# Idle matmuls on TensorE in the first two passes of an attention and expert layer

### Which function is being tuned?

```python
# attention: 16 heads of 8, blocks of 64 keys
q, k, v = split_heads(layernorm(x) @ qkv_w.T)
qb, kb = block_means(q), block_means(k)
c = einsum('bhmd,bhnd->bhmn', qb, kb) * SCALE
block_mask = (c >= top_1(c)) | eye(M)          # own block and the best one
probs = softmax(where(block_mask, q @ k.T * SCALE, -inf))
x = x + (probs @ v) @ proj_w.T + proj_b
# experts: 4 of them, 128 -> 512 -> 128, the best 2 of each token
logits = layernorm(x) @ wr + br
topk_vals, topk_idx = top_k(logits, 2)
gates = softmax(topk_vals)
y = gelu(xf @ w1 + b1) @ w2 + b2
c = gelu(b1) @ w2 + b2
out = sum over the chosen of gates * (y_sel - c_sel + c.sum(experts))
x = x + out
```

### What was edited?

A helper `keep_busy` issues matmuls of 384 float32r columns with 128 by 128 weights into the bank `y_ps`, after a wait until the bank has been read by all that used it so far. Nobody reads what they write. Sixteen stand between the transposes of the second sequence and the first scores. In the loop five stand behind `shift` in blocks 3 to 7 of the first pass and in blocks 0, 1, 5, 6 and 7 of the second: 50 in all. No other instruction is changed.

```diff
+            def keep_busy(times):
+
+                pe.wait_ge(bank_y.free, len(bank_y.at))
+                for _ in range(times):
+                    pe.matmul(y_ps[:, 0:3 * D], wqkvhi[:, 0:D], wqkvhi[:], start=True, stop=True)
...
             a_products(0)
             a_columns(1)
+            keep_busy(16)
             begin(0)
...
                     shift(b, m)
+                    if b == 0 and m >= 3 or b == 1 and m not in (2, 3, 4):
+                        keep_busy(5)
```

### Where does the old version spend its time?

How to read it: one execution, slowest core, us unless ns; L and a number is a source line. 1 busy time by engine, 2 the same in 40 slices (tenths; PEclk the granted TensorE clock), 3 DMA queues, 4 the chain that set the end, 5 groups by cost and what they waited for, 6 DMA issues and landing times.

```text
span 979.1 us, 24109 instructions
## 1 busy us (share of the span) xinstructions
PE 909.5 (93%) x9572; PEld 602.9 (62%) x9572; DVE 555.5 (57%) x1552; ACT 459.5 (47%) x740; POOL 182.8 (19%) x183
## 2 busy tenths in 40 slices
PE   2794999999999999999999999999999999999995
PEld 1463676665766666666666666666666666666662
DVE  7533636667474756657474755747475665736321
ACT  1321364463736355463736455373635446373640
POOL 5601011212102121211112121220212121210211
PEclk9965779999999999999999999999999999999998
DMA  7413060533515152442516143352615243350110
GB/s 206 126 49 83 13 203 25 144 105 99 151 55 171 32 162 83 127 122 76 174 27 189 40 143 102 105 146 63 165 29 166 79 138 102 82 157 2 56 54 14
DMA packets 96021, 99.50 MB, mean 102 GB/s; under 512 B 8968, under 2 KB 82704, under 8 KB 95888
## 3 DMA queue, kind: packets, MB, share of 16 engines
q1 hardware_dynamic: 93168, 85.19, 30.9%
q0 software_dynamic: 2544, 12.58, 4.0%
q10 hardware_dynamic: 192, 0.13, 0.1%
HBM read 48.20 MB, written 28.71 MB: 79 GB/s over the span
## 4 chain that ended last, share of the span: by engine, by line
PE 66%; DVE 17%; issue 8%; ACT 5%; SPq 1%; DMA 1%; POOL 1%; DVEq 0%; POOLq 0%; ACTq 0%
PE y_ps L400 15%; PE s_ps L309 8%; PE o_ps L343 5%; PE s_ps L332 5%; PE s_ps L258 5%; PE s_ps L260 5%; DVE rmax L649 5%; PE s_ps L259 5%; ACT hid L936 4%; PE v_ps L318 2%; PE a_ps L373 2%; PE o_ps L350 2%; PE a_ps L267 2%; DVE nmax L658 2%; SPq L1107 1%
## 5 line engine op out<-in xcount | busy, mean ns | idle before, releaser
L400 PE MATMUL y_ps<-hid,w2s 128*128 128x512 f32 x480 | 243.9, 609 | 0.0
L900 ACT ACTIVATE prob<-s_ps 128x1024 f32<-128x1024 f32 x128 | 131.1, 1025 | 222.1 <-PE s_ps L332 222.1
L649 DVE TRANSPOSE_TENSOR_REDUCE rmax<-s_ps 128x16 bf16<-128x512 f32 x256 | 167.3, 691 | 65.8 <-PE s_ps L309 65.5
L936 ACT ACTIVATE hid<-s_ps,b1s 128x512 f32<-128x512 f32 x256 | 171.4, 688 | 36.8 <-PE s_ps L260 36.5
L309 PE MATMUL s_ps<-qdiag,kv 64*128 64x512 f32 x768 | 138.4, 467 | 14.9 <-DMA kv<-kv_chosen 7.5
L309 PEld LDWEIGHTS s_ps<-qdiag,kv 64*128 64x128 f32 x768 | 86.8, 257 | 43.8 <-issue 14.7
L258 PE MATMUL s_ps<-xnhi,w1hi 128*128 128x512 f32 x256 | 112.2, 438 | 1.5
L658 DVE TENSOR_REDUCE nmax<-v_ps 16x64 bf16<-16x256 bf16 x128 | 52.4, 409 | 107.4 <-PE v_ps L325 106.8
L1036 POOL TENSOR_TENSOR yT<-yT,gate_cols 128x512 f32<-128x512 f32 x48 | 61.7, 1285 | 271.4 <-DVE gate_cols L745 271.0
L893 ACT COPY vaug<-v_ps 128x128 f32<-128x128 f32 x128 | 34.0, 266 | 156.6 <-PE v_ps L318 155.8
L332 PEld LDWEIGHTS s_ps<-nmax,hone 16*128 16x128 bf16 x2048 | 69.0, 95 | 54.9 <-issue 27.5
(11 more groups left out here) (146 smaller groups left out, 1095.7 us busy)
## 6 DMA issues: line engine op xcount, KB each, us to landing
gate_cols<-gates SPq DMA_DIRECT2D x64, 256.0 KB, 5.2
kv_table<-stage SPq DMA_DIRECT2D x16, 768.0 KB, 3.9
kv<-stage SPq DMA_DIRECT2D x16, 768.0 KB, 6.2
kv_chosen<-selected SPq DMA_DIRECT2D x15, 768.0 KB, 5.3
kv<-kv_chosen SPq DMA_DIRECT2D x15, 768.0 KB, 4.9
qdiag<-qpair SPq DMA_DIRECT2D x504, 16.0 KB
xs<-in_x SPq DMA_DIRECT2D x16, 256.0 KB, 4.4
out_x<-x SPq DMA_DIRECT2D x16, 256.0 KB, 4.7
```

Source lines behind the costliest of these rows:

```text
L400: ins = pe.matmul(dst[:], w2s[:, n, :], hid[:, n, :], start=(c == 0), stop=(c == C - 1))
L649: v.tensor_reduce(rmax[m % 2][:, half * 8:(half + 1) * 8, :], s_ps[m % 2][:, half * N:(half + 1) * N].rearrange("p (a c) -> p a c", c=32), ...
L900: act.activation(prob[m % 2][:].rearrange("p h s -> p (h s)"), s_ps[m % 2][:], ACT.Exp, scale=SCALE).then_inc(exped, 1)
L936: act.activation(hid[:, k, :], up_ps[up_bank(k)], ACT.Gelu, bias=b1s[:, k:k + 1]).then_inc(gelued, 1)
```

### How fast was the old version?

| what | value |
|---|---|
| median of 3 runs | 978.64 us (974.72 to 983.05) |
| span of the profiled execution | 979.1 us |
| TensorE matmul busy | 909.5 us, 93% of the span |
| VectorE, ScalarE, GpSimd busy | 555.5, 459.5, 182.8 us |
| mean granted TensorE clock | 0.959 |
| TensorE's share of the chain that ended last | 66% |

### What was expected?

TensorE was taken to set the pace, with gaps and often half clock in the first two passes. Savings of 2, 5.5, 3 and 4.5 less 2 made about 13 us of 978.6; 12 kept, giving 967 us, range 957 to 982.

### Faster or slower?

The edit hardly moved the run time (-0.43%).

The kernel takes 972.65 us (median of 20 runs, 968.93 to 975.26) against 977.63 us before (20 runs, 971.45 to 983.05). The ratio is 0.9957 with a 95% interval of 0.9936 to 0.9978: faster by 0.4%, some 5 us where 12 were forecast. The fastest runs of the two differ by 2.5 us, the slowest by 7.8.

The account below looks back on a forecast made before the run.

Parts of the forecast that it names:

- Dense streaming brings the clock up, small tiles do not hold it, and the idle matmuls hold it in the first pass: First two passes on TensorE: dense streaming raises the clock, small matmuls let it fall, idle matmuls add streaming; no separate size.
- Full clock takes 8 us out between 50 and 67, less 2.5 for the idle matmuls: First pass, bias products included: full clock saves about 8 us, idle matmuls cost about 2.5, leaving 5.5.
- 384 columns take 0.17 us at full clock, with part of it hidden in waits: Price per idle matmul: about 0.17 us, twice that at half clock; the loop's 50 cost 8.5 us, part inside waits.
- The 16 ahead are free and save 2 us by an earlier rise: Before the first scores: about 5 us of idle matmuls fit the 7.08 us query wait; earlier rise saves about 2 us.
- The second pass up to 111 us gains perhaps 3 us net: Work up to 111 us: the transfer gap around 80 us still lets the clock fall, yet perhaps 3 us net is gained.
- Holding the clock at 125 to 138 us saves 4.5 us less 2: Late second pass: holding the clock saves about 4.5 of 13 us, less 2 for idle matmuls.
- The chance of over 1%: Whole kernel: chance 0.52 of being faster by over 1%, against 0.37 within 1% and 0.11 slower by over 1%.
- From the third pass on the clock is full, so savings reach the end: From the loop's third pass TensorE works without a break at full clock, so whatever the first two passes save reaches the end.

### Why was the prediction right in its direction and wrong in its size?

**The main cause.** The 5 us come from the idle matmuls of the first pass, which keep TensorE at full clock from 50 to 67 us. The granted clock is 1.00 there in all six profiles that have them; in the four without them it is at half for nearly the whole stretch (three) or for part of it (one). With these 25 alone the kernel took 972.37 us, 0.9956 of before (0.9921 to 0.9991), where the whole change with its 66 took 972.65 us, 0.9957. The 16 ahead alone gave 1.0029 (0.9992 to 1.0066) and the 25 of the second pass alone 1.0006 (0.9970 to 1.0041): neither brought a gain that could be measured. Of the latter, the ten of blocks 0 and 1 alone gave 0.9973 (0.9950 to 0.9995), which the other runs don't bear out. The 50 of the loop without the 16 took 974.72 us, a ratio of 0.9993 (0.9958 to 1.0028), which is less than the first pass alone gave; the intervals overlap, and the profile of that run holds the clock from 43 to 74 us like the others. Why it gave less is open.

**Dense streaming brings the clock up, small tiles do not hold it, and the idle matmuls hold it in the first pass: right.** The granted clock is 0.50 from 50 to 62 us before and 1.00 after. The first pass's scores of block 7 start 17.11 us after those of block 4, in place of 22.04, and the 32 bias products take 3.66 us in place of 6.42. The prediction read these products as full-width ones that bring the clock up; their weights have only 4 columns (`128*4` in their row), so the rise behind them doesn't show that width matters. The Trainium skill, page "TensorE: Matmul & The Clock Gate", section "What's actually happening", says that the throttled state is the default and that activity releases it; by that rule idle matmuls are activity like any other, and the trace agrees.

**Full clock takes 8 us out between 50 and 67, less 2.5 for the idle matmuls: right for the profiled pair, too large for the median.** The stretch shrank by 4.93 us; its three groups cost 2.56, so 7.5 were taken out. The transfer of the chosen keys went out at 73.62 us in place of 78.03, as forecast for savings ahead of it. But this holds against an execution in which the clock was down for 17 us. In another execution of the same instructions up to 85 us it was down only twice for 3.4 us, the stretch took 18.69 us, and the transfer went out at 74.13 us with no idle matmul at all. The times are in line with a change that takes away slow executions more than it speeds the fast ones: before, 20 runs lie between 971.45 and 983.05 us, after between 968.93 and 975.26. That this stretch makes the difference in each run isn't shown: two runs of the kernel before with nearly the same mean granted clock, 0.965 and 0.963, took 967.65 and 980.04 us. The forecast took one profile, of 979.1 us, for all runs.

**384 columns take 0.17 us at full clock, with part of it hidden in waits: right in the price, and in the hiding only near the transfers.** With ten in place of five in the first pass each group takes 0.86 us more, 0.17 for one. From block 4 to block 7 nothing is hidden: the stretch grows by the full 2.56 us. The two groups behind it stand ahead of the wait for the chosen keys, which fell from 7.42 to 6.03 us and so hid 1.4 of their 1.7. That kernel took 976.61 us, 1.0001 of before: the whole gain was lost, 4.2 us between the medians, of which its trace shows 2.9. At half clock five took 1.90 us, 16 took 5.12.

**The 16 ahead are free and save 2 us by an earlier rise: free, but no saving.** They fit in the wait, and the first scores started at 28.93 us (29.21 before). The six matmuls of these took 1.24 us in place of 1.65, so the clock had risen, but it fell at 29.6 us, while they ran. Ahead of them TensorE had waited for 2.21 us. It rose for good at 43.2 us, no earlier than in executions without them (38 to 44 us). The scores of block 4 started at 46.55 us against 46.05, so nothing of the 2 us came, and the 16 alone gave 978.2 us (1.0029).

**The second pass up to 111 us gains perhaps 3 us net: this step failed.** The ten idle matmuls of its blocks 0 and 1 ran at half clock, 1.90 us for five. From the first scores to block 5 it took 32.91 us in place of 31.98, and the clock came back 25.5 us after the first scores, in place of 27.9. With only the first pass's idle matmuls it came back after 22.4 us and the stretch took 29.70, so these ten are not what brings the rise forward there. In the profiles without the ten the stretch took 29.18 to 31.98 us and in those with them 30.40 to 35.01, which overlap. Alone they gave 0.9973 (0.9950 to 0.9995), with the clock back after 14 us in the profiled run, so they are not shown to hurt; but the 3 us did not come on top of the first pass. Filling the 7 us wait for the chosen keys with 34 idle matmuls did not help: the clock stayed full in it, fell at 80.3 us behind it, and the kernel took 971.75 us.

**Holding the clock at 125 to 138 us saves 4.5 us less 2: seen in the profiled pair, not confirmed in the time or by another kernel.** From block 5 of the second pass to the write of the fourth table it takes 62.77 us before and 59.79 after, 3 us less. But it took 59.46 us, at full clock from 118 to 132, in a run that had no idle matmuls in this stretch, only the ten of blocks 0 and 1. The 25 of the second pass alone gave no gain, and with the fifteen of the last blocks added to the first pass the clock held until 132 us and then fell at 148 in the profiled run, where the stretch took 62.13 us. That kernel took 971.59 us, 0.9923 of the kernel before beside it (0.9908 to 0.9938), and only 0.8 us less than with the first pass alone. What the fifteen bring on the median stays open.

**The sum.** Of 13 us forecast, 5.5 were for the first pass from 50 us on, and about 5 came. The 7.5 for the row ahead (2) and for the second pass (3 and 2.5) are the terms that failed: with the first pass's 25 alone the kernel took 972.37 us, with all 66 it took 972.65. Why the second pass's terms did not come is only in part known. Ten of its idle matmuls ran at half clock, and when the clock rises and falls there differs between executions. The chance of over 1% was set too high because every term was taken to hold in every execution.

**From the third pass on the clock is full, so savings reach the end: not in every execution.** In the profile of the kernel before that the prediction was read from, the clock was at half from 602.8 to 606.2 us, and there it took 57.22 us from the write of one sequence's table to that of the next, in place of 55.57 after the change. The difference is a fifth of the 8.7 us between the two profiles, and the change has no part in it.

### What carries over to other kernels?

Idle matmuls paid here where a stretch without long waits ran at half clock behind one at full clock. In such a stretch each one is paid in full, and twice the number ate the whole gain; only those ahead of a wait are hidden. Put them first where the clock is still full and must not fall; a row in a 7 us wait held it for the wait but not for the work behind it, in which TensorE was busy for 5.88 of 10 us. Before a clock effect is priced from a profile, look at several executions of the same program: when the clock falls differs between them, and what is gained on the median is less than what a slow profile promises.

### What did the runs show of the hardware?

- The clock falls with matmuls in flight. In one profile TensorE was busy all the time from 145 to 152 us, and the clock fell at 148 us and was back at 151.6; before the change it fell at 602.8 us with TensorE busy from 600 us on, and near 50 us behind 6 us with 4.71 busy.
- The same instructions get a different clock from one execution to the next: half from 50 to 67 us in three profiles, and in a fourth only from 48.6 to 52.0 and from 58.8 to 62.2. The first lasting rise came anywhere from 38 to 44 us. The Trainium skill, page "TensorE: Matmul & The Clock Gate", section "What's actually happening", says that the monitor runs freely and doesn't start afresh with the kernel, so that the transition point varies, by 500 ns either way. The traces agree that it varies, but not by how much: here it varied by nearly 6 us from the earliest to the latest, and the measurement decides. The variation went on behind the first two passes: late falls near 603 us in one profile and near 599 and 759 us in another made the passes that they struck 1.6 to 3.0 us longer than the same passes elsewhere (about 55.6 us).
- The granted clock on the page is not to be trusted ahead of the first change that was recorded. Before, it reads 1.00 from the start, while six score matmuls took 1.58 us at 38.08 us, the time that they take at half clock, and 0.97 us at 42.45.
